# Attention to experts in one transformer layer: zero fill and output bias moved, tiles 8 to 15 reordered, their normalisation on VectorE

## What was changed

The output bias of tiles 0 to 7 is added by VectorE, in the PSUM bank of the projection, and no longer by GpSimd to the residual rows; GpSimd keeps the bias of tiles 8 to 15. The loads of projection inputs and residual rows go tile by tile and no longer four by four; the shared expert's first weights are loaded behind tile 13's and tile 15's. The normalisation of tiles 8 to 15 goes from ScalarE to VectorE; that of tiles 0 to 7 stays on ScalarE. The split of the gate weights stands behind the first three transposed tiles. TensorE turns tiles 0 to 7 in one go and runs projections 12 to 15 in one go. The three letter strings of the last halves are new. The zero fill of the dispatch buffer is issued in two pieces (halves 2 and 6) instead of four (2, 4, 6, 8).

```diff
--- before.py
+++ after.py
@@ -101,25 +101,21 @@
        "pi pmm p mmm i qpm mvvv - mmm p "
        "ip m mppm rqvvimn p m p mh mm v "
        "mp mzqp")
-LAST_FIRST = ("m v mom m lm mm v mmm em - "
-              "mm m m m m m vi m mvm - "
-              "vi ii v rmm - v nmm - hmm mv "
-              "mz mm")
-LAST_EVEN = ("mvl m mm l mm m e m mm pmo "
-             "iqp - ppmi mm vvm pm i pm p pqm "
-             "- mmp p mvvr i ppn h vvv p pq "
-             "pz pq")
-LAST_ODD = ("- - - - le i - pi i v "
-            "- p - o - - pp vv - p "
-            "- i ppp vqnv p h qppqpvvz q - pp "
-            "pp lve")
+LAST_FIRST = ("m vmo m ml m mmv m mm ie m "
+              "mm v m mm m iv - mmm - m "
+              "m iv mmi r vm n v m mm hv "
+              "m mzm")
+LAST_EVEN = ("m vl mm mlm mm om e mm m pmi "
+             "- pm mpmqm ipm v mp p pp mmm q "
+             "vivv p - rpi pnhq p vv - pz qpp "
+             "p v")
+LAST_ODD = ("- - - - - vle - pi - - "
+            "oq pp ipvi i - qp p - pp n "
+            "vv - pq p - - php vvp z pq "
+            "pp lvve")
 HALVES = 4 * NG
-ZERO_HALVES = (2, 4, 6, 8)
+ZERO_HALVES = (2, 6)
 SUMS = [7] * (HALVES - 3) + [6, 7, 6]
-
-
-RESIDUAL_BEHIND = {-2: {1: [0], 2: [1], 3: [], 4: [2], 5: [3], 6: []},
-                   -1: {1: [4], 2: [5], 3: [6], 4: [7], 5: []}}
 
 
 def adds(n):
@@ -526,17 +522,20 @@
                 load_wo()
             if v.last and v.slot == 2:
                 load_bo(v)
-                load_at(0)
+                for t in range(4):
+                    load_at(t)
             if v.last and v.slot == 3:
-                load_at(1)
-                load_xr(1)
+                for t in range(4, 8):
+                    load_at(t)
+                    load_xr(t)
             if not v.proj or v.slot % 2:
                 next_mrow(v)
             if not v.first:
                 store(v)
             if v.last and v.slot == 3:
-                load_at(2)
-                load_xr(2)
+                for t in range(8, 12):
+                    load_at(t)
+                    load_xr(t)
             if v.n in ZERO_HALVES:
                 clear(ZERO_HALVES.index(v.n))
 
@@ -559,7 +558,8 @@
             for s in range(2):
                 sp.dma_start(f32(wo[s][:]), wt_d[3, s]).then_inc(sem("wo_ld"), 16)
             sp.wait_ge(sem("pj_done"), PROJECTED)
-            load_xr(0)
+            for t in range(4):
+                load_xr(t)
 
         def load_bo(v):
 
@@ -568,21 +568,20 @@
             sp.dma_start(wg_raw[:], Wg.rearrange("(c p) e -> p c e", p=P)).then_inc(sem("wg_ld"), 16)
             sp.wait_ge(sem("st_full"), v.halves(HG * KC))
 
-        def load_at(i):
-
-            sp.wait_ge(sem(f"at_st{i % 2}"), 32 * (2 * NG + i // 2))
-            for t in range(4 * i, 4 * i + 4):
-                if t >= 4:
-                    sp.wait_ge(sem("o_full"), t - 3)
-                for s in range(2):
-                    sp.dma_start(f32(at[t % 4][s][:]), attn_cols[s][:, :, t * P:(t + 1) * P]).then_inc(sem(f"at_ld{t % 4}"), 16)
-
-        def load_xr(i):
-
-            for t in range(4 * i, 4 * i + 4):
-                if t >= 4:
-                    sp.wait_ge(sem("y_done"), t - 3)
-                sp.dma_start(xr[t % 4][:], x_rows[t * P:(t + 1) * P, :]).then_inc(sem(f"xr_ld{t % 4}"), 16)
+        def load_at(t):
+
+            if t % 4 == 0:
+                sp.wait_ge(sem(f"at_st{t // 4 % 2}"), 32 * (2 * NG + t // 8))
+            if t >= 4:
+                sp.wait_ge(sem("o_full"), t - 3)
+            for s in range(2):
+                sp.dma_start(f32(at[t % 4][s][:]), attn_cols[s][:, :, t * P:(t + 1) * P]).then_inc(sem(f"at_ld{t % 4}"), 16)
+
+        def load_xr(t):
+
+            if t >= 4:
+                sp.wait_ge(sem("y_done"), t - 3)
+            sp.dma_start(xr[t % 4][:], x_rows[t * P:(t + 1) * P, :]).then_inc(sem(f"xr_ld{t % 4}"), 16)
 
         def store(v):
 
@@ -628,12 +627,13 @@
         def load_shared(*chunks):
             load_set(sw1, sw3, sw2, 0, chunks)
 
-        sp.wait_ge(sem("den_done"), 4 * NG)
-        load_shared((13, 0), (13, 1))
         store(Half(NG - 1, 4, True))
-        load_at(3)
-        load_xr(3)
-        load_shared((2, 0), (2, 1), (13, 2), (13, 3), (13, 4), (2, 2), (13, 5), (2, 3), (2, 4), (2, 5))
+        for t in range(12, NT):
+            load_at(t)
+            load_xr(t)
+            if t == 13:
+                load_shared((13, 0))
+        load_shared((13, 1), (2, 0), (2, 1), (13, 2), (13, 3), (13, 4), (2, 2), (13, 5), (2, 3), (2, 4), (2, 5))
 
         in_set = [kc for c in range(1, FC) for kc in CONV_BEFORE[c]]
         own = [kc for c in (0, 1) for kc in CONV_OWN[c]]
@@ -721,13 +721,10 @@
                         po.wait_ge(sem("sum_done"), adds(n) + (2 * (kc - 2) + p + 1))
                     po.tensor_tensor(psum[:, pr], (prob[0] if kc == 1 else psum)[:, pr], prob[kc % RING][:, pr],
                                      ALU.add).then_inc(sem("sum_done"), 1)
-                if n >= HALVES - 2:
-                    for t in RESIDUAL_BEHIND[n - HALVES][kc]:
-                        residual(t)
 
         def residual(t):
 
-            if t == 0:
+            if t == NT // 2:
                 po.wait_ge(sem("bo_ld"), 16)
             po.wait_ge(sem(f"xr_ld{t % 4}"), t // 4 * 16 + 16)
             po.tensor_tensor(xr[t % 4][:], xr[t % 4][:], bo_bc[:], ALU.add).then_inc(sem("xb_rdy"), 1)
@@ -1107,15 +1104,13 @@
 
         for t in range(8, 12):
             project(t)
-        turn_x1(0, 4)
-        for t in (12, 13):
+        turn_x1(0, 8)
+        logits(0)
+        for t in range(12, NT):
             project(t)
-        turn_x1(4, 8)
-        logits(0)
-        for t in (14, 15):
-            project(t)
+        turn_x1(8, 12)
         logits(1)
-        turn_x1(8, NT)
+        turn_x1(12, NT)
         pe.wait_ge(sem("y_done"), NT)
         up(0, 0, 0, 512, tokens(0))
         logits(2)
@@ -1351,9 +1346,10 @@
         all_halves(ac, half, end)
 
 
-        ac.wait_ge(sem("wgp_zero"), 2)
-        ac.wait_ge(sem("wg_ld"), 16)
-        ACTV(wgp[0][:, :, 0:E], wg_raw[:], ACT.Identity).then_inc(sem("wgp_hi"), 1)
+        def wgp_split():
+            ac.wait_ge(sem("wgp_zero"), 2)
+            ac.wait_ge(sem("wg_ld"), 16)
+            ACTV(wgp[0][:, :, 0:E], wg_raw[:], ACT.Identity).then_inc(sem("wgp_hi"), 1)
 
         def x1_hi(start, stop):
             for t in range(start, stop):
@@ -1406,18 +1402,19 @@
                 ACTV(xT[0][:, :, slot_cols(k, j)], banks[j].rearrange("p (c n) -> p c n", c=DC),
                      ACT.Identity).then_inc(sem("xd_hi"), 1)
 
-        x1_hi(0, 4)
+        x1_hi(0, 3)
+        wgp_split()
+        x1_hi(3, 4)
         root(2, 8, 12)
         x1_hi(4, 8)
-        x1(2, 8, 12)
         take_logits(0)
         conv(13, 0, 0, None)
+        x1_hi(8, 11)
         root(3, 12, NT)
-        x1(3, 12, NT)
+        x1_hi(11, 12)
         take_logits(1)
-        x1_hi(8, 12)
+        x1_hi(12, NT)
         conv(13, 1, 0, None)
-        x1_hi(12, NT)
         conv(13, 2, 0, None)
         step(0, 0, 512)
         take_logits(2)
@@ -1630,8 +1627,14 @@
 
         def tile(t):
 
+            if t == 0:
+                ve.wait_ge(sem("bo_ld"), 16)
             ve.wait_ge(sem("o_full"), t + 1)
-            ve.wait_ge(sem("xb_rdy"), t + 1)
+            if t < NT // 2:
+                link(TT(pj, pj, bo_bc[:], ALU.add))
+                ve.wait_ge(sem(f"xr_ld{t % 4}"), t // 4 * 16 + 16)
+            else:
+                ve.wait_ge(sem("xb_rdy"), t - NT // 2 + 1)
             TT(rows(t), o_bank(t), xr[t % 4][:], ALU.add).then_inc(sem("y_done"), 1)
             ve.wait_ge(sem("y_done"), t + 1)
             link(nc.vector.bn_stats(st6[:, t], rows(t)))
@@ -1655,6 +1658,13 @@
             nc.vector.scalar_tensor_tensor(out=ln_shift[:, start:stop], in0=mv[:, start:stop, 0], scalar=-1.0, in1=scale,
                                            op0=ALU.mult, op1=ALU.mult).then_inc(sem("ln_shift"), 1)
 
+        def x1(k, start, stop):
+
+            ve.wait_ge(sem("ln_shift"), k)
+            for t in range(start, stop):
+                TS(rows(t), rows(t), ln_scale[:, t:t + 1], ln_shift[:, t:t + 1], ALU.mult,
+                   ALU.add).then_inc(sem("x1_rdy"), 1)
+
         def end(v):
             variances(0, 8)
             scales(1, 0, 8)
@@ -1664,9 +1674,6 @@
 
         all_halves(ve, half, end)
 
-
-        ve.wait_ge(sem("wgp_hi"), 1)
-        TT(wgp[1][:, :, 0:E], wg_raw[:], f32(wgp[0][:, :, 0:E]), ALU.subtract).then_inc(sem("wgp_lo"), 1)
 
         def x1_rest(start, stop):
             for t in range(start, stop):
@@ -1696,19 +1703,25 @@
         for t in range(8, 12):
             tile(t)
         variances(8, 12)
-        x1_rest(0, 4)
+        x1_rest(0, 3)
+        ve.wait_ge(sem("wgp_hi"), 1)
+        TT(wgp[1][:, :, 0:E], wg_raw[:], f32(wgp[0][:, :, 0:E]), ALU.subtract).then_inc(sem("wgp_lo"), 1)
+        x1_rest(3, 4)
         scales(2, 8, 12)
```

(9 more changed lines are left out.)

## The program it belongs to

```python
def lora_linear(x, W, b, Bm, Am):
    out = jnp.einsum('bld,od->blo', x, W) + b
    upd = jnp.einsum('blr,or->blo', jnp.einsum('bld,rd->blr', x, Bm), Am)
    return out + SCALING * upd
q, k, v = (_split(lora_linear(x, ...)) for each of q, k, v)
attn = jax.nn.softmax(jnp.einsum('bhqd,bhkd->bhqk', q, k) * SCALE, axis=-1)
out = jnp.einsum('bhqk,bhkd->bhqd', attn, v)
attn_out = lora_linear(out.transpose(0, 2, 1, 3).reshape(B, L, 512), Wo, bo, Bo, Ao)

x = _layernorm(x + attn_out)                      # x1
probs = jax.nn.softmax(xt @ Wg, axis=-1)          # xt: x1 as 2048 rows
eidx = jnp.argmax(probs, axis=-1)
...                                               # position in the expert, capacity 256
xd = jnp.zeros((E * C, d)).at[flat].set(xt, mode='drop')
h = jax.nn.silu(xd @ W1) * (xd @ W3)              # per expert
out = jnp.take(h @ W2, ...) * (gate * keep)
shared = jax.nn.silu(xt @ sw1) * (xt @ sw3) @ sw2
x = _layernorm(x + out + shared)
```

## Baseline

| | before |
|---|---|
| median of 3 runs | 1114.56 us (1114.07 to 1114.78) |
| the profiled execution, its time | 1112.12 us |
| its span | 1110.5 us |
| PE busy | 1050.1 us (95%) |
| DVE busy | 715.0 us (64%) |
| ACT busy | 560.4 us (50%) |
| POOL busy | 550.4 us (50%) |
| mean granted TensorE clock | 0.978 of full speed |

### Profiler output for the unedited kernel

One profiled execution on the slowest core, in us unless ns is written; L12 is line 12 of the kernel. 1 busy time (PEld: TensorE's weight loads), 2 busy tenths in 40 slices (PEclk: granted clock), 3 DMA queues, 4 the chain that ended last, 5 costly groups with the idle time before them and its releaser, 6 DMA issues.

```text
span 1110.5 us, 16104 instructions
## 1 busy us (share of the span) xinstructions
PE 1050.1 (95%) x5574; PEld 734.1 (66%) x5574; DVE 715.0 (64%) x1183; ACT 560.4 (50%) x984; POOL 550.4 (50%) x303
## 2 busy tenths in 40 slices
PE   4899999999899998999999888899999999999995
PEld 3777645465464655545445557678899999998884
DVE  4337978878678786887887346353376666664163
ACT  4220465656456564665755543532356656663125
POOL 2100488988769988788988972056000000004500
PEclk9899999999899999999999999899999999999998
DMA  8656351423615145241442464162367777775603
GB/s 283 194 177 190 88 131 49 98 65 81 166 48 137 26 110 138 54 118 48 98 160 86 133 190 152 38 208 45 84 198 220 217 231 224 229 209 121 89 1 151
DMA packets 165333, 146.79 MB, mean 132 GB/s; under 512 B 44097, under 2 KB 128321, under 8 KB 165008
## 3 DMA queue, kind: packets, MB, share of 16 engines
q1 hardware_dynamic: 158608, 129.97, 41.8%
q0 software_dynamic: 6656, 15.93, 5.2%
HBM read 85.75 MB, written 35.67 MB: 109 GB/s over the span
## 4 chain that ended last, share of the span: by engine, by line
PE 78%; DVE 6%; SPq 4%; ACT 4%; DMA 3%; issue 3%; POOL 2%; ACTq 0%; DVEq 0%
PE bank L797 19%; PE bank L943 12%; PE bank L891 10%; PE bank L956 10%; PE bank L1087 9%; PE bank L879 8%; PE bank L852 3%; PE bank L1001 2%; PE bank L968 2%; DVE mx L1557 1%; SPq L457 1%; SPq L470 1%; DMA xr<-in_L_attn_x_dram 1%; PE bank L804 1%; DMA raw<-in_L_ffn_W_dram 1%
## 5 line engine op out<-in xcount | busy, mean ns | idle before, releaser
L1308 ACT ACTIVATE prob<-bank 128x512 f32<-128x512 f32 x512 | 290.1, 597 | 207.0 <-PE bank L943 199.2
L1557 DVE TENSOR_REDUCE mx<-bank 128x1 f32<-128x512 f32 x512 | 325.1, 680 | 86.3 <-PE bank L891 83.3
L722 POOL TENSOR_TENSOR psum<-psum,prob 128x1024 f32<-128x1024 f32 x156 | 366.9, 2385 | 5.5 <-ACT prob L1308 5.5
L943 PE MATMUL bank<-Qs,Ks 97*128 97x512 f32 x512 | 210.0, 428 | 0.9 <-DMA Qs<-mrow 0.9
L891 PE MATMUL bank<-Ks,Qs 96*128 96x512 f32 x512 | 185.7, 407 | 3.3 <-DVE mx L1557 1.8
L943 PEld LDWEIGHTS bank<-Qs,Ks 97*128 97x128 f32 x512 | 95.4, 190 | 106.4 <-ACT prob L1308 73.3
L956 PE MATMUL bank<-prob,V 128*32 128x512 f32 x1024 | 131.1, 602 | 0.0
L891 PEld LDWEIGHTS bank<-Ks,Qs 96*128 96x128 f32 x512 | 97.4, 190 | 50.2 <-DVE mx L1557 21.8
L776 POOL DMA_DIRECT2D oe_d<-oe_sb x16 | 8.7, 546 | 231.2 <-ACT oe_sb L1441 230.1
L722 POOL TENSOR_TENSOR psum<-prob,prob 128x1024 f32<-128x1024 f32 x32 | 75.8, 2390 | 67.9 <-ACT prob L1308 38.7
L879 PE MATMUL bank<-xThi,Wsl 128*128 128x512 f32 x256 | 100.6, 404 | 7.9 <-DMA bcol<-in_L_attn_bk_dram 7.1
(11 more groups left out here) (243 smaller groups left out, 2082.8 us busy)
## 6 DMA issues: line engine op xcount, KB each, us to landing
raw<-in_L_ffn_W_dram SPq DMA_DIRECT2D x120, 256.0 KB, 3.7
Ks<-plane_khi SPq DMA_DIRECT2D x64, 128.0 KB, 2.6
Qs<-plane_qhi SPq DMA_DIRECT2D x64, 128.0 KB, 2.3
raw<-in_L_ffn_sw_dram SPq DMA_DIRECT2D x30, 256.0 KB, 4.2
xin<-in_L_attn_x_dram SPq DMA_DIRECT2D x16, 256.0 KB, 5.3
v_d<-v_sb POOLq DMA_DIRECT2D x16, 256.0 KB, 3.3
Wsl<-wt_d SPq DMA_DIRECT2D x16, 256.0 KB, 3.7
Ks<-plane_klo SPq DMA_DIRECT2D x32, 128.0 KB, 2.5
```

Source lines behind the costliest of these rows:

```text
L722: po.tensor_tensor(psum[:, pr], (prob[0] if kc == 1 else psum)[:, pr], prob[kc % RING][:, pr], ALU.add).then_inc(sem("sum_done"), 1)
L943: nc.tensor.matmul(score_at(v, i), Ks[v.b][0:97, hh, kc * P:(kc + 1) * P], Qs[v.b][0:97, hh, v.hf * HALF:(v.hf + 1) * HALF], start=True, s ...
L1308: ACTV(prob[kc % RING][:, hh, :], score_at(v, i), ACT.Exp, scale=SCALE).then_inc(sem("exp_done"), 1)
L1557: ins = RED(mx[(hf + ahead) % 2][:, 4 * hh + qt, part:part + 1], src, AX.X, ALU.max)
```

## Expected

TensorE was taken to bound the kernel except at attention's handover. Idle time gives 2.5 and 7.5 us, the clock 2.5, later loads take 2: 10.5 us off 1114.6, expecting 1104 us, between 1098 and 1111.

## Timing with the edit

The edit saved 2.4% of the run time.

| | before | changed |
|---|---|---|
| median, same chip | 1114.32 us (1111.93 to 1114.78) | 1087.08 us (1085.46 to 1087.59) |
| span of the profiled execution | 1110.5 us | 1083.8 us |
| PE busy | 1050.1 us | 1038.2 us (96%) |
| DVE busy | 715.0 us | 725.8 us (67%) |
| POOL busy | 550.4 us | 541.2 us (50%) |

The ratio is 0.9757, 95% interval 0.974 to 0.9775: 27 us faster, where 10.5 us were forecast. Timed again on another chip the changed kernel stood at 0.9789 (0.9765 to 0.9813).

A forecast was written before the change was run, and what follows sets the result against it.

The forecast's parts named there:

- The zero fill would neither give nor cost anything visible: Dispatch buffer's zero fill: issuing it in two halves instead of four was put at no visible gain or cost.
- The clock would give 2.5 us: Attention's handover, 615 to 705 us: of about 7 us lost to slow matmuls, 2.5 us would come back.
- 2.5 us of idle time would go at attention's end and 7.5 us behind it: TensorE's idle time: about 2.5 of 4.9 us back at 615 to 655 us, about 7.5 of 10.4 at 655 to 705.
- GpSimd sets the end of the last attention halves: Last attention halves: GpSimd ends the denominator sums and carries 16 residual adds; the change takes out eight, 10.3 us.
- A later split of an attention output, ahead of tile 8's loads, would cost 2 us: Last but one half's output: its split comes three score steps later, ahead of tile 8's loads, costing about 2 us.
- The residual rows leave earlier because loads go tile by tile: Tile 8's residual rows, issued behind eight projection loads, would leave about 3.3 us earlier with one tile's loads at a time.
- The order behind attention leaves a gap before the last turned tiles: Normalisation of tiles 12 to 15: 2.9 us on ScalarE without TensorE work; afterwards eight transposes and second logits lie beside it.
- Eight bias adds and eight normalisations on VectorE would fit in: VectorE, busy 30.8 us of 50, gets eight PSUM bias adds of 0.69 us and eight normalisations of at most 0.7.
- the feared wait of each projection for the shared bank: First eight projections: in the slower case each waits another 0.7 us for the shared bank, put at 5.8 us.
- What is gained stays gained: After the handover, from 705 us on: TensorE is full again, so the gain, 10.5 us in sum, is kept.
- The slower case at 1119 us: Handover: shared-bank waits 5.8 us, tile 8 delayed 3 us or more, VectorE chains keep the gaps; slower 0.08.

## Review

### Why the prediction had the direction right and the size wrong

The forecast was 10.5 us less, 1104 us with a range down to 1098; the change brought 27 us less, 1087 us. The main cause of the difference from the forecast is the zero fill: moving it out of two halves was worth 9.4 us of the profiled span, measured alone in the kernel before (1110.5 to 1101.1 us), and about 7 us by the timed ratio (0.9935). Another 16.8 us come from the end of attention (8.1 us) and the stage behind it (8.6 us), where 10.5 us were expected. There the difference is the lower clock (7.25 us came back, 2.5 were forecast) and a cost of 2 us that did not appear.

- **The zero fill would neither give nor cost anything visible: this step failed.** It was put at nothing without a reason and without a look at SyncE's queue. Before the change, a 1 MB fill was issued in halves 4 and 8, directly ahead of the next head group's projection weights. In half 4 the issue of the first two weight loads took 6.07 us instead of 1.97 us, and the granted clock was 0.50 from 295 to 300 us. TensorE waited 4.0 and 3.1 us for the weights in the two halves, against 1.0 and 1.2 us in the changed kernel. The two stretches became 5.5 and 3.5 us shorter. With two 2 MB fills put into halves 4 and 8 of the changed kernel, the waits were 7.5 and 7.3 us and the kernel took 1103.5 us. The page before showed the sign of it: its group of projection matmuls (L879) had 7.9 us of idle time ahead of it, 7.1 us of it ended by a DMA, more than any other matmul group that it lists. The Trainium skill, DMA: Bandwidth & Descriptors, section "Queues, rings and completion order", says that what SyncE issues runs on its one ring on each DMA engine and is consumed in ring order; the traces agree, with the first weight loads taking 1.97, 6.07 and 8.76 us to issue behind 0, 1 and 2 MB of zeros. A share of the DMA bandwidth taken by the zeros would delay the weights as well; no run separates the two.

- **The clock would give 2.5 us: mis-sized.** From the end of the thirteenth half to the full matmul row behind the tail the same matmuls (626 and 625 recorded) were busy 124.5 us at a mean granted clock of 0.94 before, and 117.3 us at 1.00 after: 7.25 us. The forecast had put the slow matmuls at about 7 us itself and then took a third of it. It also took TensorE as full again from 705 us on, but the row of 60 matmuls there took 15.3 us before and 14.0 us after. Before the change, the slow stretches stood behind idle time: 0.72 behind 2.1 us of it at 615 to 620 us, 0.50 behind 4.1 us at 695 to 700 us. Not every gap had one behind it: with the bias adds back on GpSimd, TensorE idled 5.0 us at attention's end and the clock stayed at 1.00. And in a second execution of the changed kernel, with the same idle time behind attention (6.6 us), the clock was 0.96 there, and the matmuls took 1.4 us more. What decides between these cases is open.

- **2.5 us of idle time would go at attention's end and 7.5 us behind it: the sum was right by luck.** Together 9.6 us went, against 10 forecast. But at attention's end all 5.6 us went, twice the forecast, and behind it only 3.9 of 10.4 us, half the forecast. The 6.5 us that are left behind attention end each time with VectorE's split of turned rows; the last of them comes directly behind 1.92 us of the normalisation that VectorE was given. How much of the 6.5 us is due to that normalisation was not measured.

- **GpSimd sets the end of the last attention halves: right in kind.** Before the change TensorE waited 4.9 us there for GpSimd's sums. With the eight bias adds back on GpSimd, the last three halves took 78.8 us instead of 72.9 us, and TensorE waited for GpSimd's sums again. So taking them off was worth 5.9 us of the 8.1 us gained there; putting the old letter strings back alone cost 2.8 us.

- **A later split of an attention output, ahead of tile 8's loads, would cost 2 us: did not happen.** In the changed kernel the projection of tile 8 starts at 637.84 us, in the same moment in which the last denominator sum ends, so its loads were there in time, and TensorE is never idle from 570.6 to 643.4 us. The three score steps were taken as delay of the end, while they were slack.

- **The residual rows leave earlier because loads go tile by tile: wrong as a cause.** With loads four by four in the changed kernel, and the two kernels timed together, it took 1088.0 us against 1089.9 us, with overlapping intervals of the ratios. And with the loads tile by tile but the old order behind attention, that stage was as long as before. There GpSimd's add for tile 8 had ended at 643.6 us, while VectorE stood 4.65 us waiting for the gate split and took tile 8 at 652.2 us. So the gate split ahead of tile 8, which stands behind four of GpSimd's adds, was what held VectorE.

- **The order behind attention leaves a gap before the last turned tiles: right in kind.** With the old order put back alone, together with the normalisation on ScalarE, TensorE waited 4.25 us again, the clock fell to 0.91, and the stage took 60.2 us, against 51.0 and 52.6 us in two executions of the changed kernel and 59.6 us in the one before. Which part of this is the normalisation on VectorE and which the order was not measured.

- **Eight bias adds and eight normalisations on VectorE would fit in: right for the adds, not shown for the normalisations.** VectorE has 10.8 us more work. The adds took 0.70 us each and left TensorE without any idle time at attention's end, so the feared wait of each projection for the shared bank did not come. Four of the normalisations took 0.88 us each, above the 0.7 us that were allowed, and four 0.48 us.

- **What is gained stays gained: right.** Behind the first full matmul row of the shared expert and logits the two kernels take 390.4 and 389.4 us.

- **The slower case at 1119 us.** It did not happen. It is also not the sum of its parts: eight waits of 0.7 us are 5.6 us and not 5.8 us, and with the 3 us of a late tile 8 they lead from 1114.6 to about 1123 us, unless something is set against them that the forecast does not name.

### What to carry to other kernels

Before a background transfer is called free, look at what is issued behind it in the same queue and when that is needed: in this kernel two megabytes of zeros behind the last load of a half cost nothing visible, and one megabyte ahead of loads that TensorE needed cost 3.5 to 5.5 us. When a gap closes ahead of slow matmuls, count the slow matmuls behind it with it; here they were 7.25 us beside 9.6 us of waiting. Check a forecast part by part: here a sum of idle time that came out within half a microsecond was made of one part at twice and one at half its size. Intervals between marks in the trace that both kernels share, such as the store at the end of each half, find a gain that lies outside the stage one was looking at.

### What the runs showed of the hardware

A small operation of VectorE was held until a running operation of GpSimd ended. In the changed kernel (VectorE, then GpSimd; start, us):

```profile
654.69 0.16 DVE L1655 TENSOR_TENSOR ln_t<-ln_t,ln_v 128x4 f32<-128x4 f32 x1
654.88 1.20 DVE L1656 TENSOR_SCALAR ln_t<-ln_t 128x4 f32<-128x4 f32 x1
656.11 0.17 DVE L1657 TENSOR_TENSOR ln_scale<-ln_r,ln_t 128x4 f32<-128x4 f32 x1
...
659.12 3.53 DVE L1665 TENSOR_SCALAR rows_b<-rows_b,ln_scale,ln_shift 128x512 f32<-128x512 f32 x4
...
675.95 0.17 DVE L1656 TENSOR_SCALAR ln_t<-ln_t 128x4 f32<-128x4 f32 x1
...
676.55 1.92 DVE L1665 TENSOR_SCALAR rows_b<-rows_b,ln_scale,ln_shift 128x512 f32<-128x512 f32 x4
```

```profile
654.79 1.26 POOL L730 TENSOR_TENSOR xr<-xr,bo_bc 128x512 f32<-128x512 f32 x1 [1.07 <-DMA xr<-in_L_attn_x_dram]
658.44 1.29 POOL L730 TENSOR_TENSOR xr<-xr,bo_bc 128x512 f32<-128x512 f32 x1 [2.39 <-DMA xr<-in_L_attn_x_dram]
660.66 1.42 POOL L730 TENSOR_TENSOR xr<-xr,bo_bc 128x512 f32<-128x512 f32 x1 [0.93 <-DMA xr<-in_L_attn_x_dram]
```

The same operation on 128x4 elements (L1656) took 1.20 us beside GpSimd's add and 0.17 us without one. It ended at 656.08 us, as the add did (656.05 us). Four normalisations took 3.53 us beside two of GpSimd's adds and 1.92 us without. The Trainium skill, SBUF — State Buffer, section "SBUF: two separate sides", states that VectorE and GpSimd share a pair of ports that one of them holds for its whole instruction, where VectorE runs in a mode that uses two ports or reads two inputs from SBUF. These rows agree as far as the hold goes; they do not show in which mode VectorE ran. The held operation lies on the chain that ended last: VectorE's split behind it ends a wait of TensorE of 2.1 us at 657.2 us. How much of that wait is due to the hold was not measured.
